# Row scale of the fourth layer's input norm moved behind the norm, warm-up fillers of TensorE left out, four orders changed

### What does this kernel compute?

```python
h = relu(layernorm(x)); x = x + L0(h, adj, nodemask)
h = relu(layernorm(x)); x = x + L1(h, adj)
h = relu(layernorm(x)); x = x + L2(h, adj)
h = relu(layernorm(x)); x = x + L3(h, adj)

def L3(x, adj):                      # x is h here: the residual inside adds h
    H = (adj != 0)
    Dn = 1 / sum_e(H * adj[first row]);  Be = 1 / sum(H, axis=1)
    conv(x, W, b) = Dn * (H @ (Be * (H.T @ (x @ W.T)))) + b
    y = relu(conv(x, W1, b1))
    y = layer_norm(y, gamma, beta)
    return conv(y, W2, b2) + x
```

### What does the change do?

Layer 3 divides by the standard deviation of each row in another place. Before: squares, variance, power, shift, and then H = relu(rstd * x + shift). After: the residual of layer 2 is made with its sign turned (XB = -x), so that H = relu(D * (x - mean)) needs the sum of the row alone; rstd (now in `rstd3`, both steps of it on GpSimd) is multiplied into a second copy of G for `gather` (`scaleR`, two VectorE operations a pair), and the residual b2 + x + rstd * H is made by GpSimd (b2 - XB) and then VectorE in one operation a graph (`xbh`, which was on GpSimd). The variance and shift steps of layer 3 leave VectorE. `scatter` goes on using G without the row scale. On TensorE the nine filler products go, and one of 12 warm-ups. The lists of all four engines are ordered anew.

```diff
-        fill_a.1 fill_b.1 turn0.0 fill_c.1 m0 m1 gather0.0 vecs project0_a.0 project0_b.0 gather0.1 turn0.1 turn0.2
-        turn0.3 turn_w.0 gather0.2 gather0.3 project0_a.1 project0_b.1 project0_b.2 turn_w.1 project0_b.3
+        turn0.0 m0 m1 gather0.0 vecs project0_b.0 project0_a.0 turn0.1 turn0.2 gather0.1 gather0.2 turn_w.0 turn0.3
+        project0_a.1 project0_b.1 project0_b.2 turn_w.1 gather0.3 project0_a.2 project0_a.3 project0_b.3 turn1.0
...
-WARM_UPS = 12
-FILLERS = {"fill_a": 3, "fill_b": 3, "fill_c": 3}
+WARM_UPS = 11
...
+            def rstd_of_sums(g):
+
+                pool.wait_ge(s_consts, HALF)
+                pool.wait_ge(s_sumsq[3], g + 1)
+                gp.tensor_scalar(var[g][:, :], sumsq[g][:, :], 1.0 / D, EPS * D * D, ALU.mult, ALU.add).then_inc(s_var[3], 1)
+                pool.wait_ge(s_var[3], g + 1)
+                gp.tensor_tensor(rstd3[g][:, :], var[g][:, :], minus_half[:, :], ALU.pow).then_inc(s_rstd[3], 1)
...
-                    gp.tensor_tensor(xb[g][:, :, :], XB[g][:, :, :], wide(b2_bc), ALU.add).then_inc(s_xb, 1)
-                if step == "xbh":
-                    pool.wait_ge(s_xb, g + 1)
-                    pool.wait_ge(s_h[3], 2 * g + 2)
-                    gp.tensor_tensor(xb[g][:, :, :], xb[g][:, :, :], H[g][:, :, :], ALU.add).then_inc(s_xbh, 1)
+                    gp.tensor_tensor(xb[g][:, :, :], wide(b2_bc), XB[g][:, :, :], ALU.subtract).then_inc(s_xb, 1)
...
-            def normalise(l, g):
-
-                act.wait_ge(s_shift[l], g + 1)
+            def centre(l, g):
+
                 for b in range(PAIR):
-                    sc.activation(H[g][:, b, :], X[l][g][:, b, :], ACT.Relu, bias=nmr[g][:, b:b + 1],
-                                  scale=rstd[g][:, b:b + 1]).then_inc(s_h[l], 1)
+                    act.wait_ge(s_X[l], 2 * g + b + 1)
+                    sc.activation(H[g][:, b, :], X[l][g][:, b, :], ACT.Relu, bias=total[g][:, b:b + 1], scale=-float(D)
+                                  ).then_inc(s_h[l], 1)
...
+                if step == "xbh":
+                    dve.wait_ge(s_xb, g + 1)
+                    dve.wait_ge(s_h[3], 2 * g + 2)
+                    dve.wait_ge(s_rstd[3], g + 1)
+                    for b in range(PAIR):
+                        last = v.scalar_tensor_tensor(xb[g][:, b, :], H[g][:, b, :], rstd3[g][:, b:b + 1], xb[g][:, b, :],
+                                                      ALU.mult, ALU.add)
+                    last.then_inc(s_xbh, 1)
+                if step == "scaleR":
+
+                    dve.wait_ge(s_GD, g + 1)
+                    dve.wait_ge(s_rstd[3], g + 1)
+                    for b in range(PAIR):
+                        last = v.tensor_scalar(Gr[g][:, b, :], G[g][:, b, 0:P], rstd3[g][:, b:b + 1], None, ALU.mult)
+                    last.then_inc(s_Gr, 1)
...
-                        last = v.tensor_scalar(ratio[g][:, b:b + 1], asum[:, g, b:b + 1], inv[g][:, b:b + 1], -1.0, ALU.mult, ALU.mult)
+                        last = v.tensor_scalar(ratio[g][:, b:b + 1], asum[:, g, b:b + 1], inv[g][:, b:b + 1], None, ALU.mult)
...
-                                               ALU.mult, ALU.subtract, accum_out=total[g][:, b:b + 1]).then_inc(s_X[3], 1)
+                                               ALU.mult, ALU.add, accum_out=total[g][:, b:b + 1]).then_inc(s_X[3], 1)
...
-                if step in FILLERS:
-                    warm(FILLERS[step])
...
-                    pe.wait_ge(s_GD, g + 1)
+                    pe.wait_ge(s_Gr, g + 1)
                     for b in range(PAIR):
                         for c in range(C):
-                            last = product(quarters(g, A)[:, c, b, :], [(H[g][:, b, chunk(c)], G[g][:, b, 0:P])])
+                            last = product(quarters(g, A)[:, c, b, :], [(H[g][:, b, chunk(c)], Gr[g][:, b, :])])
```

More of the change, by code:

```diff
@@ L23 @@
     "tensor": """
-        fill_a.1 fill_b.1 turn0.0 fill_c.1 m0 m1 gather0.0 vecs project0_a.0 project0_b.0 gather0.1 turn0.1 turn0.2
-        turn0.3 turn_w.0 gather0.2 gather0.3 project0_a.1 project0_b.1 project0_b.2 turn_w.1 project0_b.3
-        project0_a.2 project0_a.3 turn1.0 turn_w.2 gram.0 gram.1 turn_w.3 mix1.0 values1a.0 values1b.0 turn1.1
-        gram.2 scores1.0 gram.3 values1a.1 mix1.1 turn1.2 average1.0 turn1.3 scores1.1 values1b.1 mix1.2 bw2
-        values1a.2 values1b.2 scores1.2 turn2.0 mix1.3 average1.1 average1.2 values1a.3 values1b.3 turn2.1 hidden2.0
@@ new lines @@
+        project0_a.1 project0_b.1 project0_b.2 turn_w.1 gather0.3 project0_a.2 project0_a.3 project0_b.3 turn1.0
+        turn_w.2 gram.0 turn_w.3 gram.1 mix1.0 values1a.0 values1b.0 turn1.1 scores1.0 gram.2 gram.3 values1a.1
+        mix1.1 turn1.2 average1.0 turn1.3 scores1.1 values1b.1 mix1.2 bw2 values1a.2 values1b.2 scores1.2 turn2.0
+        mix1.3 average1.1 values1a.3 values1b.3 average1.2 turn2.1 hidden2.0 scores1.3 turn_s.0 turn2.2 hidden2.1
+        average1.3 turn_s.1 hidden2.2 average2.0 turn_s.2 turn2.3 average2.1 turn_D.0 hidden2.3 turn_D.1 average2.2
@@ L34 @@
+        turn_s.3 gather.0 turn_D.2 gather.1 first_0.0 first_1.0 first_1.1 average2.3 gather.2 first_0.1 turn_D.3
+        second_b.0 first_1.2 first_0.2 second_a.0 gather.3 second_a.1 turn_sq.0 turn_sq.1 first_0.3 first_1.3
+        second_b.1 second_b.2 turn_sq.2 second_a.2 second_a.3 turn_sq.3 second_b.3 scatter_a.0 scatter_a.1
+        scatter_a.2 scatter_b.0 scatter_b.1 scatter_b.2 scatter_a.3 scatter_b.3
     """,
     "vector": """
-        stats0.0 var0.0 lo0.0 has.0 binv.0 lo_m0 lo_wv0 stats0.1 var0.1 stats0.2 out_vecs var0.2 stats0.3 var0.3
@@ L37 @@
[L37 to L45, removed]
+        stats0.0 var0.0 lo0.0 lo_m0 has.0 binv.0 lo_wv0 stats0.1 var0.1 stats0.2 out_vecs var0.2 lo_m1 stats0.3
@@ new lines @@
+        var0.3 w0_b.0 w0_a.0 lo0.1 wmax.0 has.1 lo0.2 binv.1 soft.0 x1.0 w0_a.1 w0_b.1 wa wmax.1 var1.0 lo0.3 asum
+        shift1.0 soft.1 w0_b.2 x1.1 w0_a.2 w0_a.3 w0_b.3 var1.1 wmax.2 lo1.0 wmax.3 has.2 shift1.1 has.3 soft.2 x1.2
+        soft.3 binv.2 binv.3 x1.3 var1.2 lo1.1 r1.0 var1.3 shift1.2 p1.0 shift1.3 v1.0 deg.0 lo1.2 x2.0 deg.1 deg.2
+        lo1.3 r1.1 out_bw2 stats2.0 r1.2 p1.1 v1.1 p1.2 v1.2 hi_w31 x2.1 lo2.0 stats2.1 aggr2.0 aggr2.1 x2.2 s2.0
+        lo2.1 r1.3 stats2.2 p1.3 v1.3 lo2.2 s2.1 aggr2.2 x2.3 a2.0 stats2.3 s2.2 aggr2.3 a2.1 x3.0 lo2.3 x3.1 a2.2
@@ L46 @@
+        s2.3 scaleG.0 scaleG.1 scaleR.0 x3.2 scaleR.1 lo3.0 deg.3 hi_w32 a2.3 lo3.1 scaleG.2 scaleR.2 lo_h_0.0 x3.3
+        lo_h_1.0 lo3.2 xbh.0 xbh.1 xbh.2 scaleG.3 lo_h_0.1 scaleR.3 lo_h_1.1 lo3.3 var_h_b.0 lo_h_1.2 var_h_a.0
+        var_h_a.1 lo_h_0.2 xbh.3 var_h_b.1 lo_h_1.3 lo_h_0.3 var_h_b.2 z_b.0 z_a.0 z_b.1 z_b.2 var_h_a.2 var_h_a.3
+        z_a.1 z_a.2 z_a.3 var_h_b.3 out_a.0 out_a.1 out_a.2 out_b.0 z_b.3 out_b.1 out_b.2 out_a.3 out_b.3
     """,
     "scalar": """
-        norm0.0 hi0.0 hi_m0 hi_wv0 gathered0.0 hi_m1 norm0.1 norm0.2 norm0.3 gathered0.1 hi0.1 hi0.2 hi0.3 exp0.0
@@ L49 @@
-        hi_wv1 gathered0.2 gathered0.3 sq1.0 exp0.1 norm1.0 sq1.1 hi1.0 gram_out.0 exp0.2 exp0.3 u1.0 norm1.1 sq1.2
-        hi1.1 sq1.3 gram_out.1 exp1.0 norm1.2 norm1.3 u1.1 hi1.2 hi1.3 gram_out.2 norm2.0 u1.2 hi_w2 gram_out.3
+        norm0.0 hi0.0 hi_m0 hi_wv0 gathered0.0 hi_m1 norm0.1 norm0.2 hi0.1 hi0.2 norm0.3 gathered0.1 gathered0.2
+        exp0.0 hi_wv1 sq1.0 hi0.3 hi_w2 gathered0.3 exp0.1 norm1.0 sq1.1 hi1.0 gram_out.0 exp0.2 exp0.3 u1.0 norm1.1
+        sq1.2 hi1.1 sq1.3 gram_out.1 exp1.0 norm1.2 norm1.3 u1.1 hi1.2 gram_out.2 hi1.3 gram_out.3 norm2.0 u1.2
@@ L51 @@
         exp1.1 exp1.2 hi2.0 u1.3 norm2.1 hi2.1 norm2.2 exp1.3 hi2.2 tanh2.0 leaky.0 y2.0 exp2.0 tanh2.1 leaky.1 y2.1
[L52 to L55, removed]
+        exp2.1 norm2.3 tanh2.2 hi2.3 leaky.2 y2.2 exp2.2 sq3.0 sq3.1 norm3.0 norm3.1 tanh2.3 hi3.0 sq3.2 leaky.3
@@ L56 @@
+        y2.3 exp2.3 hi3.1 relu_0.0 norm3.2 hi_h_0.0 square_0.0 relu_1.0 square_1.0 hi_h_1.0 relu_1.1 hi3.2 hi_h_1.1
+        norm3.3 relu_0.1 sq3.3 square_0.1 hi_h_0.1 relu_1.2 square_1.1 hi3.3 hi_h_1.2 relu_0.2 square_0.2 square_1.2
+        hi_h_0.2 relu_0.3 square_0.3 relu_1.3 square_1.3 hi_h_1.3 hi_h_0.3
     """,
     "gpsimd": """
-        rstd0.0 masked.0 bqk scaled.0 rstd0.1 masked.1 rstd0.2 masked.2 rstd0.3 masked.3 lo_wv1 scaled.1 rstd1.0
-        beta rstd1.1 full1.0 scaled.2 scaled.3 rstd1.2 rstd1.3 full1.1 gamma full1.2 full1.3 lo_w2 rstd2.0 lo_w31
@@ L60 @@
-        rstd2.1 rstd2.2 rstd2.3 rstd3.0 rstd3.1 xb.0 xb.1 xb.2 lo_w32 rstd3.2 sqsum.0 xbh.0 xbh.1 rstd3.3 xb.3
-        sqsum.1 xbh.2 xbh.3 rstd_h_a.0 rstd_h_a.1 rstd_h_b.0 sqsum.2 sqsum.3 rstd_h_b.1 rstd_h_b.2 rstd_h_a.2
-        rstd_h_a.3 rstd_h_b.3
-    """,
-}
-WARM_UPS = 12
-FILLERS = {"fill_a": 3, "fill_b": 3, "fill_c": 3}
+        rstd0.0 masked.0 bqk scaled.0 rstd0.1 masked.1 rstd0.2 masked.2 rstd0.3 scaled.1 masked.3 rstd1.0 beta
+        lo_wv1 rstd1.1 full1.0 scaled.2 scaled.3 rstd1.2 rstd1.3 full1.1 gamma full1.2 full1.3 lo_w2 rstd2.0 rstd2.1
@@ L69, in program @@
```

(54 more changed lines are left out.)

### What does the profiler show before the change?

How to read it: one execution, slowest core, us unless ns; L and a number is a source line. 1 busy time by engine, 2 the same in 40 slices (tenths; PEclk the granted TensorE clock), 3 DMA queues, 4 the chain that set the end, 5 groups by cost and what they waited for, 6 DMA issues and landing times.

```text
span 105.4 us, 2267 instructions; the slowest of 8 cores (103.9 to 105.4 us)
## 1 busy us (share of the span) xinstructions
PE 98.7 (94%) x680; PEld 90.8 (86%) x680; DVE 79.2 (75%) x357; ACT 71.1 (67%) x196; POOL 62.0 (59%) x90
## 2 busy tenths in 40 slices
PE   6999999999999999999999997889999999999950
PEld 6999888988898798999899775679999999999920
DVE  0504869799999998977997898999584627498970
ACT  6113367974879998593564999999989949940000
POOL 4123256452977579994393314397688799897300
PEclk9999999999999999999999999999999999999999
DMA  3989999300000000000000000000000000000055
GB/s 99 267 257 290 319 351 342 129 0 0 3 0 3 0 6 0 3 0 0 0 6 0 0 0 0 0 3 6 0 3 0 0 6 0 0 0 0 0 201 198
DMA packets 3435, 6.57 MB, mean 62 GB/s; under 512 B 352, under 2 KB 1632, under 8 KB 3424
## 3 DMA queue, kind: packets, MB, share of 16 engines
q1 hardware_dynamic: 3424, 6.44, 18.8%
HBM read 5.39 MB, written 1.05 MB: 61 GB/s over the span
## 4 chain that ended last, share of the span: by engine, by line
PE 79%; ACT 9%; DVE 6%; issue 2%; DVEq 0%; POOL 0%; POOLq 0%
PE psum L841 64%; PE psum L898 7%; PE psum L837 7%; DVE XA L621 2%; ACT H L430 2%; ACT tT L437 2%; ACT ea L504 1%; DVE H L616 1%; ACT tT L515 1%; ACT vy L529 1%; DVE vy L785 1%; ACT hT_hi L443 1%; ACT psum L535 0%; ACT ecol L507 0%; DVE hT L606 0%
## 5 line engine op out<-in xcount | busy, mean ns | idle before, releaser
L311 POOL TENSOR_TENSOR rstd<-var,minus_half 128x2 f32<-128x2 f32 x12 | 8.9, 743 | 14.8 <-DVE var L577 8.5
L590 DVE TENSOR_TENSOR hT_lo<-psum,hT_hi 128x512 fp32r<-128x512 f32 x16 | 10.7, 684 | 6.9 <-ACT hT_hi L443 4.8
L443 ACT ACTIVATE hT_hi<-psum 128x512 fp32r<-128x512 f32 x12 | 6.9, 595 | 4.5 <-PE psum L837 4.4
L430 ACT ACTIVATE H<-XB,nmr,rstd 128x256 f32<-128x256 f32 x16 | 8.7, 594 | 1.1 <-DVE nmr L583 1.1
L841 PE MATMUL psum<-pw_lo,hidden_hi 128*128 128x258 f32 x32 | 9.4, 295 | 0.0
L841 PE MATMUL psum<-hT_lo,pw_hi 128*128 128x256 f32 x32 | 9.3, 291 | 0.0
L841 PE MATMUL psum<-pw_hi,hidden_lo 128*128 128x258 f32 x32 | 9.0, 283 | 0.0
L841 PE MATMUL psum<-pw_hi,hidden_hi 128*128 128x258 f32 x32 | 9.0, 282 | 0.0
L898 PE MATMUL psum<-ones 128*128 128x128 f32 x42 | 8.0, 376 | 1.0 <-POOL ones L291 1.0
L841 PE MATMUL psum<-hT_hi,pw_hi 128*128 128x256 f32 x32 | 8.9, 277 | 0.0
L841 PE MATMUL psum<-hT_hi,pw_lo 128*128 128x256 f32 x32 | 8.9, 277 | 0.0
(11 more groups left out here) (167 smaller groups left out, 352.2 us busy)
## 6 DMA issues: line engine op xcount, KB each, us to landing
XA<-in_x_dram SPq DMA_DIRECT2D x4, 256.0 KB, 7.4
raw<-in_w_dram SPq DMA_DIRECT2D x2, 512.0 KB, 10.3
out_dram<-XA SPq DMA_DIRECT2D x3, 256.0 KB, 2.2
raw<-in_wqk_dram SPq DMA_DIRECT2D x1, 524.0 KB, 4.8
raw<-in_wqk_dram SPq DMA_DIRECT2D x1, 513.0 KB, 5.8
adjT<-in_adjT_dram SPq DMA_DIRECT2D x4, 128.0 KB, 7.2
wv<-in_wv_dram SPq DMA_DIRECT2D x2, 256.0 KB, 7.7
adj<-in_adj_dram SPq DMA_DIRECT2D x1, 512.0 KB, 9.5
```

What stands on the lines that cost most here:

```text
L311: gp.tensor_tensor(rstd[g][:, :], var[g][:, :], minus_half[:, :], ALU.pow).then_inc(s_rstd[l], 1)
L430: sc.activation(H[g][:, b, :], X[l][g][:, b, :], ACT.Relu, bias=nmr[g][:, b:b + 1], scale=rstd[g][:, b:b + 1]).then_inc(s_h[l], 1)
L443: sc.activation(hT_hi[g][:, :, :, :], quarters(g, A), ACT.Copy).then_inc(s_hi[l], 1)
L590: v.tensor_tensor(hT_lo[g][:, :, :, :].rearrange("p c b n -> p (c b n)"), flat(g, A), hT_hi[g][:, :, :, :].bitcast(F32).rearrange("p c b n ...
```

### How fast was the old version?

| what | value |
|---|---|
| median of 3 executions | 106.87 us (106.87 to 107.14) |
| profiled execution, its own time | 107.18 us |
| its span, slowest core (core 2) | 105.4 us; the cores 103.9 to 105.4 |
| mean granted TensorE clock of that core | 1.000 |
| busy | PE 98.7, PEld 90.8, DVE 79.2, ACT 71.1, POOL 62.0 us |
| chain that ended last | PE 79%, ACT 9%, DVE 6% |
| TensorE's share of busy time, by 40 slices | `6999999999999999999999997889999999999950` |

### What happened to the run time?

Change in run time: -0.26%.

The kernel after took 106.75 us (median of 20 executions, the fastest 106.16), the kernel before beside it 106.88 us. The ratio of the two is 0.9974, with a 95% interval of 0.9962 to 0.9987: faster by 0.26%, which is 0.28 us (0.14 to 0.41).

What follows compares the result with a forecast made beforehand. TensorE was taken to bound the kernel, with time to win only at the head, the entry into layer 3 and the hardly touched tail: 106.9 - 1.5 - 0.5 = 104.9 us, range 103.7 to 106.3.

Steps and rivals of the forecast that it cites:

- the head: Kernel start up to the first weight product m0, where products of ones nothing reads hold it up; forecast gain 1.5 us.
- TensorE bounds the kernel, so only its gaps can be won: TensorE busy without break 9.29 to 30.80 and 70 to 97 us; only start, layer 3 entry and tail can give time.
- VectorE's added work fits in its idle time and costs nothing: From 70 to 97 us, VectorE's added work (xbh, scaleR) and the order fit in 8.3 us idle, costing nothing.
- The head moves by up to 2.9 us, of which half is kept: At the start, dropping 20 of 42 passes moves m0 at best 2.9 us forward, to about 6.2; 1.5 us kept.
- The half was taken off for the low half of the value weights: After m0, the projection needs low value weights VectorE made at 11.99 to 12.68 us; so only 1.5 us counted.
- 0.5 us at the entry into layer 3: Between 63.2 and 70 us TensorE has 1.3 us idle; the new norm wins 0.5, as ScalarE stays full.
- The way to slower: Lower clock at the start eats that gain, and late G copies hold gather: about 107.8 us; slower given 0.07.
- a clock that stays low through the first weight products: Without fillers TensorE pauses before turn0.0, its clock stays lower through m0 and m1, and their 3.63 us double.
- late copies of G that hold `gather`: In layer 3, late G copies hold gather; with the start's gain also eaten, the time is about 107.8 us.

### Why was the prediction wrong?

**The main cause.** The change gains about 1.1 us in the head and about 0.5 us through the norm and the orders, and loses 1.2 to 1.3 us to a new wait: the VectorE operations that multiply the row scale into the second copy of G are held while GpSimd works, and `gather`, the product with that copy, stands still on TensorE for 1.19 us at the third pair of graphs (pair 2). What is left is 0.28 us. With the same scaling done in a form of the operation that also writes a sum, the operations took 0.34 us each instead of up to 2.21, the gap was gone, and the kernel took 105.07 us (one execution); with only GpSimd's order changed it took 105.32 and 105.78 us (two executions); both against 106.6 us for the change as it is. These few times also hold the luck of when the weights landed: the path behind the first weight product fell by 1.10 and 1.01 us. The firmest pair of runs is the one with the old fillers put back, where the first weight product starts at the same time in both (9.13 and 9.12 us): the change of GpSimd's order took the kernel from a ratio of 1.0077 (1.0052 to 1.0101) to 0.9930 (0.9909 to 0.9952) of the kernel before.

**"TensorE bounds the kernel, so only its gaps can be won": right.** The time followed the start of the first weight product and the path of TensorE behind it: the latest start went from 9.13 to 8.01 us and the time from there to the last scatter from 92.12 to 92.98 us, together -0.26 us against 0.28 us measured. Over all eight kernels that were run, the time is 5.2 to 6.2 us more than the sum of these two.

**"VectorE's added work fits in its idle time and costs nothing": this is the step that failed.** The sum of the work did fit: VectorE had 8.3 us idle in the 27 us behind the entry. The prediction compared sums of busy time; what counted was how long one operation of 0.28 us can be held. The first of pair 2 started at 72.40 us, 0.1 us after GpSimd had begun an operation of 1.29 us, and ended 0.08 us behind it, at 73.68; at 73.56 GpSimd had begun the next, of 2.18 us, and the second operation ended 0.08 us behind that one, at 75.82. The profile before has no VectorE operation there that was held, so its rows could not give the number. But it shows GpSimd busy 23.0 of 27 us, which made such a meeting likely, and one such meeting in layer 1 with the sides changed (core 2):

```profile
38.37 1.24 POOL L311 TENSOR_TENSOR rstd<-var,minus_half 128x2 f32<-128x2 f32 x1 [0.47 <-DVE var L577]
38.38 0.68 DVE L668 CAST pw_hi<-raw 128x1024 fp32r<-128x1024 f32 x1
```

This power operation of GpSimd has a median of 0.70 us; beside VectorE's cast it took 1.24. The prediction took GpSimd's busy time as load that the change relieves, and not as a thing in VectorE's way.

The Trainium skill, "SBUF — State Buffer", section "Who interferes with whom", says that VectorE and GpSimd share a pair of SBUF ports under an exclusive lock, that the plain `tensor_scalar` can use it and the form that writes out its accumulator does not, and that the one that comes second blocks in full. By that rule the trace agrees: 2.21 us held in the plain form, 0.34 us in the other, amid the same GpSimd work. The other direction shows in the kernel after as well: GpSimd's power operation at 69.94 us took 1.15 us instead of 0.69, beside a VectorE cast that ran from 69.85 to 70.53 us.

**"The head moves by up to 2.9 us, of which half is kept": too large.** The head is worth 1.1 us beside the rest of the change (time with the fillers put back, 1.0103 times that without), and 0.76 us (0.43 to 1.10) alone in the kernel before. The term taken, 1.5 us, was half of that. The first weight product can't start before its weights land, and the prediction read that landing, 6.03 us, from one core. The cores differ: with the fillers gone one started at 6.31 us and gained 2.7 us, while another waited for its weights until 8.01 and gained nothing. In the kernel before one core had already waited for them until 8.73 us. The time is the slowest core's, so the term had to be made with the latest landing. The half was taken off for the low half of the value weights, and no wait of TensorE for them shows in the kernel after or with the fillers alone taken out. There part of the earlier start was given back elsewhere, on one core 0.47 us at the second load of weights.

**"0.5 us at the entry into layer 3": right in size.** TensorE's three gaps there went from 0.63, 0.40 and 0.27 us to 0.36, 0.34 and 0.16 us, 0.44 us less. With the fillers put back and GpSimd's order changed, so that the held operations cost little, the path from the first weight product to the last scatter was 91.61 us against 92.12. How much of it is the norm and how much the orders, no run tells.

**The way to slower.** It named a clock that stays low through the first weight products, and late copies of G that hold `gather`. The first did not come: the two products took 3.63 to 4.00 us on the eight cores, near the 3.63 us before, and not twice that, although TensorE paused on the slowest core 0.95 us ahead of the transposes and 1.09 us ahead of the first product; the granted clock is 1.00 there, the upper of its two levels, and the passes start 0.216 us apart as before. The second did come, by a mechanism that the prediction had not named, and it ate the gain.

### What carries over to other kernels?

Before an operation is added to VectorE, ask not only whether there is idle time, but what GpSimd runs at that moment: a plain scaling from SBUF to SBUF can last as long as GpSimd's operation does, and twice in a row when GpSimd's operations follow each other closely. Look for one line whose minimum and maximum lie far apart (276 against 2214 ns) and compare its ends with GpSimd's. The form that was not held (here the same scaling with a sum), or the long GpSimd operation moved ahead, costs little. For a term at the start of a multi-core kernel, read the landing of the data on every core and use the latest.

### What did the runs show of the hardware that was not expected?

- Two VectorE operations of 0.28 us each (0.48 us for the pair when nothing holds them) took 3.42 us together. The second did not slip in when the first was through: GpSimd's next operation had started 0.05 us before it (73.56 against 73.61 us), and held it for 2.21 us.
- The time held stands in the profile as busy time of the VectorE operation, not as idle time: VectorE's busy total rose by 6.1 us (79.2 to 85.3), of which the three long operations account for 3.7 us over their usual length.
- The form that also writes the sum cost 0.34 us and a read of 0.08 us, against 0.28 us for the plain form at 128 columns.
- Not every meeting holds. At 66.14 us a scaling operation started 0.12 us before the end of a GpSimd operation of 0.19 us and took its usual 0.28 us.
- The residual operation that the change moved to VectorE (two inputs from SBUF, 0.47 us) was held too, once on every core, where GpSimd's order or the form of the scaling was changed: about 0.84 us with the order and 0.94 us with the form, each ending 0.28 us behind the end of GpSimd's running operation. So the form with the sum frees the scaling alone.
